# W_k and W_v staged as f32 in W_q's buffers and cast by VectorE, squares of the last rows ahead, W_o scaled in halves

## What was changed

SyncE loads W_k and then W_v in eight f32 pieces of 512 KB each into W_q's two f32 staging buffers, as the pieces of W_q (for W_k) or of W_k (for W_v) in them have been cast; VectorE casts all sixteen, before its first slot. TensorE waits for these casts in place of GpSimd's loads. GpSimd's loads of the second x tile wait for the sixth cast, and the four small constant loads stand behind the pieces in SyncE's order. W_o is scaled in two halves, with the second three slots later, and each half of the projection waits for its own. ScalarE takes the first half-row squares of the last four row tiles ahead of the full squares of the four before them, and VectorE takes the reciprocals of those four inside the work of the first of the last row tiles.

```
     d_yr, d_y, d_yl = sems("d_yr", ROWS), sems("d_y", ROWS), sem("d_yl")
 
     v_ms, g_wo = sem("v_ms"), sem("g_wo")
+    v_wkv, d_stage = sem("v_wkv"), sems("d_stage", 8)
     p_qkv, a_qe, v_ks = sem("p_qkv"), sem("a_qe"), sem("v_ks")
     p_sc, v_m, p_upd, v_st, g_st, v_z = (sem("p_sc"), sem("v_m"), sem("p_upd"), sem("v_st"),
                                          sem("g_st"), sem("v_z"))
...
                         ).then_inc(d_x0[i], 16)
             for hf in range(2):
                 sp_wq(e, hf, i)
+        for m, Wd in [(0, wkT_d), (1, wvT_d)]:
+            for j in range(8):
+                sp_stage(e, m, j, Wd)
         for dst, src in [(nw_col, nw_d), (mask, mask_d), (identf, identf_d), (bfc_sb, bfc_d)]:
             e.dma_start(out=dst[:], in_=src).then_inc(d_const, 16)
         for n in range(NG):
...
         e.dma_start(out=wq_f32[hf][:, i * 1024:i * 1024 + 1024],
                     in_=wqT_d[hf, :, i * 1024:i * 1024 + 1024]).then_inc(d_wq[4 * hf + i], 16)
 
+    def staged(j):
+        return wq_f32[j % 2][:, j // 2 * 1024:j // 2 * 1024 + 1024]
+
+    def sp_stage(e, m, j, Wd):
+
+        if m == 0:
+            e.wait_ge(v_wq if j % 2 else a_wq, j // 2 + 1)
+        else:
+            e.wait_ge(v_wkv, j + 1)
+        e.dma_start(out=staged(j), in_=Wd[j // 4, :, 1024 * (j % 4):1024 * (j % 4) + 1024]
+                    ).then_inc(d_stage[j], 16)
+
     def wq_half(hf, i):
         return WqT[:, hf * 4096 + i * 1024:hf * 4096 + i * 1024 + 1024]
 
     def sp_jobs(e, n):
         if n == W0 - 4:
-            e.wait_ge(v_wq, 4)
+            e.wait_ge(v_wkv, 16)
             for r in range(NRING):
                 sp_ring(e, r)
         for j in wmax_at(n):
...
 
 
     def gpsimd_prog(e):
-        for i in range(3):
+        for i in range(2):
             e.wait_ge(d_x0[i], 16)
             e.wait_ge(d_wq[i], 16)
             e.wait_ge(d_wq[4 + i], 16)
-        pool_weight(e, 1, WkT, wkT_d)
-        pool_weight(e, 2, WvT, wvT_d)
+        e.wait_ge(v_wkv, 6)
         for i in range(3):
             pool_xf(e, 1, i)
         for n in range(NG):
...
                 pool_jobs(e, n)
                 if s == 3 and c + 1 < NCH:
                     pool_state(e, c)
+                if n == NG + NS + 3:
+                    pool_wo(e, 1)
                 if n == NG:
                     e.wait_ge(p_qkv, NG)
                     pool_weight(e, 3, WoT, woT_d)
                     e.dma_start(out=loraN[0:48, :], in_=afcN_d).then_inc(d_lora, 16)
                     e.dma_start(out=loraW[64:112, :], in_=aprojN_d).then_inc(d_lora, 16)
                 if n == NG + NS:
-                    pool_wo(e)
+                    pool_wo(e, 0)
                 if s == 2 and c >= 3:
                     pool_x1(e, c - 3)
         for i in range(4):
...
                 e.dma_start(out=Wbuf[:, at], in_=Wd[hf, :, 2048 * i:2048 * i + 2048]
                             ).then_inc(d_w[2 * m + hf], 16)
 
-    def pool_wo(e):
+    def pool_wo(e, hf):
 
         e.wait_ge(d_const, 64)
-        e.wait_ge(d_w[6], 32)
-        e.wait_ge(d_w[7], 32)
-        for h in range(H):
+        e.wait_ge(d_w[6 + hf], 32)
+        for h in range(4 * hf, 4 * hf + 4):
             e.tensor_scalar(WoT[:, h * D:(h + 1) * D], WoT[:, h * D:(h + 1) * D], nw_col[:], 0.0,
                             OP.mult, OP.add).then_inc(g_wo, 1)
 
...
         if g == 0 and t > 0:
             e.wait_ge(d_xf[t % 2], 48 * ((t + 1) // 2))
         if t == 0 and g in (8, 12):
-            e.wait_ge(d_w[g // 4], 32)
+            e.wait_ge(v_wkv, g - 4)
         if t == 0 and g in (16, 20):
-            e.wait_ge(d_w[g // 4], 32)
+            e.wait_ge(v_wkv, g - 4)
         pq = wait_bank(e, ("q", n)) if part[0] == 0 else bank_of(("q", n))
         xf = x_fm[t % 2]
         for dc in range(*part):
...
     def pe_wo(e, c, hf):
         if hf == 0:
             e.wait_ge(d_oT[c % 2], 16 * (c // 2 + 1))
-            if c == 0:
-                e.wait_ge(g_wo, H)
+        if c == 0:
+            e.wait_ge(g_wo, 4 * hf + 4)
         po = wait_bank(e, ("w", 2 * c + hf))
         for h in range(H):
             mm = e.matmul(po[:], o2f_sb[c % 2][:, h * 128:h * 128 + 128],
...
 
     def dve_var2(e, gr):
         e.wait_ge(v_mn, gr + 1)
-        e.wait_ge(a_s2, gr + 1)
+        e.wait_ge(a_s2, gr + 1 if gr < NCH - ROWS else gr + 5)
         e.scalar_tensor_tensor(R2(4, gr), R2(2, gr), R2(2, gr), R2(3, gr),
                                OP.mult, OP.subtract).then_inc(v_var, 1)
 
...
         e.tensor_scalar(R2(2, gr), R2(0, gr), R2(1, gr), -1.0 / D, OP.add, OP.mult
                         ).then_inc(v_mn, 1)
         e.wait_ge(v_mn, NCH - 4 + 2 * r + 1)
-        e.wait_ge(a_s2, NCH - 4 + r + 1)
+        e.wait_ge(a_s2, NCH - 8 + r + 1)
         e.scalar_tensor_tensor(R2(6, gr), R2(2, gr), R2(2, gr), R2(3, gr),
                                OP.mult, OP.subtract).then_inc(v_mn, 1)
+        if r == 0:
+            for first in range(NCH - ROWS, NCH - 4):
+                dve_norm(e, first)
         e.wait_ge(v_mn, NCH - 4 + 2 * r + 2)
         e.wait_ge(a_s2, NCH + r + 1)
         e.tensor_tensor(R2(4, gr), R2(6, gr), R2(7, gr), OP.subtract).then_inc(v_var, 1)
...
             e.wait_ge(d_wq[4 + i], 16)
             e.tensor_copy(wq_half(1, i), wq_hi[:, i * 1024:i * 1024 + 1024]).then_inc(v_wq, 1)
         e.wait_ge(v_ms, 10)
+        for m, Wbuf in [(0, WkT), (1, WvT)]:
+            for j in range(8):
+                e.wait_ge(d_stage[j], 16 * (m + 1))
+                e.tensor_copy(Wbuf[:, 1024 * j:1024 * j + 1024], staged(j)).then_inc(v_wkv, 1)
         for n in range(NG):
             dve_slot(e, n)
         for c in range(NCH + 3):
...
                 for gr in range(ROWS * t, ROWS * t + 4):
                     dve_var2(e, gr)
                 for gr in range(ROWS * t, ROWS * t + 4):
-                    dve_norm(e, gr)
+                    if t < NT2 - 1:
+                        dve_norm(e, gr)
 
 
     def act_fill(e, f):
...
 
                 e.wait_ge(p_o, CPT * (t - 1))
                 e.wait_ge(v_ks, 8 * (t - 1))
+            if n == NG:
+                e.wait_ge(v_wkv, 16)
             e.wait_ge(p_qkv, n + 1)
             src = q_bank(n) if n < H else bank_of(("q", n))[:]
             e.copy(qkv_dst(n), src.rearrange("p (c x) -> p c x", x=128)
...
         t, r = gr // ROWS, gr % ROWS
         e.wait_ge(v_up, o_no(t, 5, r) if r < 4 else o_no(t, 6, r - 4))
         if gr > 0:
-            e.wait_ge(a_s2, gr)
+            e.wait_ge(a_s2, gr if gr < NCH - ROWS else gr + 4)
         e.activation(junk[:], xr[r][:], AF.Square, scale=float(D) ** -0.5,
                      accum_out=R2(3, gr)).then_inc(a_s2, 1)
 
...
         col, r = 1 - i // 4, i % 4
         gr = NCH - 4 + r
         e.wait_ge(v_up, o_no(NT2 - 1, 4 if col else 6, r))
-        e.wait_ge(a_s2, NCH - 4 + i)
+        e.wait_ge(a_s2, NCH - 8 + i if i < 4 else NCH - 4 + i)
         e.activation(junk[:, 0:512], xr[gr % ROWS][:, col * 512:col * 512 + 512], AF.Square,
                      scale=float(D) ** -0.5, accum_out=R2(3 if col else 7, gr)).then_inc(a_s2, 1)
 
...
                         act_std(e, gr)
                 for kind in GELUS:
                     act_f(e, t, i, kind)
+            if t == NT2 - 1:
+                for r in range(4):
+                    act_half(e, r)
             for gr in range(ROWS * t, ROWS * t + 4):
                 act_square(e, gr)
             for gr in range(ROWS * t, ROWS * t + 4):
                 act_std(e, gr)
-        for r in range(4):
-            act_half(e, r)
         act_last(e)
 
     with nc.Block() as block:
```

## What the kernel has to compute

```
# x: (8, 8192, 1024) f32, one sequence per core; D = 1024, H = 8 heads of 128
q, k, v = x @ Wq.T, x @ Wk.T, x @ Wv.T            # per head
o  = causal linear attention in chunks of 64       # (q k^T * tril) v + q state, no softmax
o  = o / max(|sum(q * cumsum(k))|, 1)
x1 = layernorm(x + rmsnorm(o, norm_w) @ Wo.T)
h  = gelu(x1 @ fake_quant(W_fc).T + b_fc + 2 * (x1 @ A_fc.T) @ B_fc.T)      # 4096 wide
y  = layernorm(x1 + h @ fake_quant(W_proj).T + b_proj + 2 * (h @ A_proj.T) @ B_proj.T)
```

## The kernel as it stood

| what | us |
|---|---|
| measured, median of 3 | 2640.25 (2639.68 to 3020.71) |
| the profiled execution, its time | 2640.26 |
| its span, slowest core (all: 2630.2 to 2638.7) | 2638.7 |
| TensorE matmuls busy | 2594.8 (98%) |
| VectorE, ScalarE, GpSimd busy | 1669.0, 982.3, 595.3 |
| TensorE waits, first pieces of W_q (4 waits) | 14.2 |
| TensorE waits, W_k (1 wait) | 4.8 |
| granted clock, as a share of full speed, 30 to 34 us | 1.00 |
| granted clock, 34 to 38 us | 0.64 |

### Profiler output for the unedited kernel

One profiled execution on the slowest core, in us unless ns is written; L12 is line 12 of the kernel. 1 busy time (PEld: TensorE's weight loads), 2 busy tenths in 40 slices (PEclk: granted clock), 3 DMA queues, 4 the chain that ended last, 5 costly groups with the idle time before them and its releaser, 6 DMA issues.

```text
span 2638.7 us, 43313 instructions; the slowest of 8 cores (2630.2 to 2638.7 us)
## 1 busy us (share of the span) xinstructions
PE 2594.8 (98%) x13478; PEld 1224.2 (46%) x13478; DVE 1669.0 (63%) x2914; ACT 982.3 (37%) x1706; POOL 595.3 (23%) x593
## 2 busy tenths in 40 slices
PE   7999999999999999999999999999999999999998
PEld 3455554444444445444444444444444444444443
DVE  2688887888778875464664664664664664664663
ACT  2333333333333334750540640541631631522622
POOL 1323333444444443230110210210110210200301
PEclk9999999999999999999999999999999999999999
DMA  9999998999999998685765775764875865864742
GB/s 193 189 243 251 246 248 203 254 253 253 220 244 246 243 225 217 155 248 196 234 194 192 224 204 188 229 212 179 243 209 172 246 217 169 244 210 162 240 175 94
DMA packets 370830, 564.88 MB, mean 214 GB/s; under 512 B 214624, under 2 KB 290528, under 8 KB 354176
## 3 DMA queue, kind: packets, MB, share of 16 engines
q1 hardware_dynamic: 337568, 451.78, 64.3%
q0 software_dynamic: 32896, 110.08, 14.0%
q10 hardware_dynamic: 144, 0.26, 0.0%
HBM read 418.89 MB, written 115.34 MB: 202 GB/s over the span
## 4 chain that ended last, share of the span: by engine, by line
PE 92%; DVE 3%; DMA 2%; issue 1%; SPq 1%; ACT 1%; DVEq 0%; POOL 0%; ACTq 0%; POOLq 0%
PE pB L973 29%; PE pB L946 27%; PE pR L721 15%; PE pR L806 8%; PE pR L726 6%; PE pR L892 2%; PE pS L782 1%; PE pA L791 1%; PE pA L794 1%; DMA wst<-wfcT 1%; PE pA L765 1%; DVE ksum L1013 1%; PE pS L837 1%; DMA wq_hi<-wqT 1%; SPq L535 0%
## 5 line engine op out<-in xcount | busy, mean ns | idle before, releaser
L973 PE MATMUL pB<-ring,h_sb 128*128 128x512 bf16 x3520 | 761.0, 379 | 0.0
L946 PE MATMUL pB<-x,ring 128*128 128x512 bf16 x3360 | 726.7, 379 | 0.8 <-ACT s1b L1437 0.8
L973 PEld LDWEIGHTS pB<-ring,h_sb 128*128 128x128 bf16 x3520 | 344.3, 98 | 415.4
L946 PEld LDWEIGHTS pB<-x,ring 128*128 128x128 bf16 x3360 | 328.7, 98 | 397.5 <-issue 2.8
L1255 DVE SCALAR_TENSOR_TENSOR xr<-pB,svm,xr 128x512 f32<-128x512 f32 x224 | 168.1, 751 | 343.7 <-PE pB L973 343.7
L1509 ACT ACTIVATE junk<-xr 128x1024 bf16<-128x1024 f32 x60 | 63.4, 1057 | 678.8 <-DVE xr L1255 678.8
L704 POOL DMA_DIRECT2D y<-xr x63 | 34.7, 552 | 965.4 <-DVE xr L1278 954.6
L806 PE MATMUL pR<-WoT,o2f 128*128 128x512 bf16 x1024 | 243.4, 381 | 1.3 <-ACT k_sb L1462 0.8
L721 PE MATMUL pR<-x_fm,WkT 128*128 128x512 bf16 x1024 | 236.5, 381 | 4.8 <-DMA WkT<-wkT 4.8
L726 PE MATMUL pR<-WvT,x_fm 128*128 128x512 bf16 x1024 | 234.3, 380 | 0.1
L721 PE MATMUL pR<-x_fm,WqT 128*128 128x512 bf16 x960 | 220.7, 379 | 0.0
(11 more groups left out here) (121 smaller groups left out, 2823.7 us busy)
## 6 DMA issues: line engine op xcount, KB each, us to landing
ring<-wpq SPq DMA_DIRECT2D x112, 1024.0 KB, 6.8
ring<-wf SPq DMA_DIRECT2D x120, 896.0 KB, 9.4
xr<-x SPq DMA_DIRECT2D x64, 512.0 KB, 7.7
wst<-wfcT SPq DMA_DIRECT2D x64, 512.0 KB, 6.3
x1s<-xr POOLq DMA_DIRECT2D x64, 512.0 KB, 6.9
wst<-wprojT SPq DMA_DIRECT2D x64, 512.0 KB, 6.7
xr<-x1s SPq DMA_DIRECT2D x64, 512.0 KB, 12.0
y<-xr POOLq DMA_DIRECT2D x63, 512.0 KB, 6.3
```

Of the source, the lines that this page charges most:

```text
L946: mm = e.matmul(bank[:], piece[:, 896 * kc + 128 * m:896 * kc + 128 * m + 128], x2[:, 2048 * xb + 512 * kc:2048 * xb + 512 * kc + 512], st ...
L973: mm = e.matmul(banks[r][:], h_sb[:, at:at + 128], piece[:, 512 * k:512 * k + 512], start=(p in (1, 2, 5) and hf == 0 and k == 0), stop=(h ...
```

## On the chip

Run time stayed within half a per cent, up by 0.35%.

The change made the kernel slower: 2645.66 us (median of 14 executions) against 2638.99 us (14 executions), which is 0.25% more; the ratio over the executions is 1.0035 with a 95% interval of 1.0021 to 1.0050. The profiled execution took 2642.14 us, the lowest of the 14, with a span of 2640.6 us on its slowest core.

A forecast was written before the change was run, and what follows sets the result against it. The prediction took TensorE to bound the kernel over the whole span, with gains only where it waits: 2640.25 - 0.5 (start) - 0.7 (first output projection) - 2.8 (end) = 2636.2 us, range 2632 to 2643 us.

The forecast's parts named there:

- The later pieces arrive about as fast as TensorE uses them: At the start, after the first half of W_k: later weight pieces were claimed to keep pace with TensorE; no separate size given.
- the strongest way to a slower time: GpSimd's x loads take half the DMA time amid W_k and W_v pieces; two 3.5 us stalls, about 2643 us.
- The start on W_k: At the start: W_k's first-half pieces follow in SyncE's queue, so TensorE starts slightly earlier; a gain of 0.5 us.
- W_o in halves: At the first output projection: removes a wait of 0.80 us and part of the state copy's; a gain of 0.7 us.
- The end: After TensorE's last matmul: earlier squares and later reciprocals move each link forward by roughly 3 us; taken as 2.8 us.
- the slow clock behind TensorE's gap ahead of W_k: At the start: the slow clock stays, as a TensorE gap of four microseconds remains.

## Afterwards

### Why the prediction was wrong

It forecast 2636.2 us, a small gain, with 2632 to 2643 us as the range; 2645.66 us was measured, 0.25% above the 2638.99 us of the kernel before.

**The main cause.** The second x tile, loaded by GpSimd, was released while SyncE's W_v pieces were in flight. Two queues then shared the DMA, and the tile needed last took the time of the weights needed first. On the slowest core two pieces of W_v came after 5.8 and 4.9 us instead of 1.3 to 1.9 us. From the first to the eighth cast W_v took 18.4 us in the mean of the cores, against 11.1 us when the x loads were held back until all of it was cast. The difference of 7.3 us is close to what the x tile needs by itself, an estimate of 6.6 us from its 2 MB read as f32 at the 320 GB/s of the loads before. TensorE waited for W_v on every core, 4.0 us in the mean, where it had not waited at all. With the slow clock behind these waits, 0.8 us in the mean, it reached the second tile 4.9 us later (68.94 against 64.05 us in the mean of the cores). With W_v alone given back to GpSimd, ahead of x in one queue and released at the same moment, TensorE reached the second tile at 65.08 us against 69.55 us for the change beside it, and the time fell from 2647.5 us to 2641.3 and 2643.9 us. With the x tile loaded earlier still, the stall moved to W_k (13.8 us on the slowest core, 2655.72 us); with it loaded after all of W_v, the waits for W_v were gone and a wait of about 2 us for x came instead.

**"The later pieces arrive about as fast as TensorE uses them"** is the step that failed. It took the pace of one queue by itself and left out x, which had to pass in the same time. The prediction named this collision as the strongest way to a slower time and priced it at 2643 us: two stalls of 3.5 us, one at the second half of W_k and one at the first of W_v. The collision came, but the stalls came a stage later, at the two halves of W_v, since the first pieces of W_v (three on the slowest core) still arrived at the old pace after the x loads had been asked for. The mistake was to hold it for the less likely case, though the code showed the x loads released at the sixth of sixteen casts, with ten pieces still to come.

**The start on W_k: a gain of 0.5 us.** No gain is shown. The first profile has 0.25 us in the mean (34.30 against 34.55 us), but in the five profiled executions that load W_k through SyncE from the same moment the mean lay at 34.3, 34.5, 35.4, 35.7 and 35.9 us, and in the two that load it through GpSimd at 34.3 and 34.6 us. The latest core, which matters more to this metric than a mean, started at 37.3 to 38.2 us in the five and at 35.3 and 35.5 us in the two. The view that the transfers and not the issuing engine set this start fits; the forecast left out that the cores would drift apart. What spreads them was not tried.

**W_o in halves: a gain of 0.7 us.** Wrong in sign, as far as one profile of each kernel shows. The wait of 0.80 us at the first projection, which the forecast priced, stood on one of the eight cores of before only, with 0.2 us on a second: there was at most 0.1 us in the mean to win. And GpSimd came 12 us earlier to its next x load, which then went ahead of what SyncE loads for VectorE. With the old loading put back, and only the halves of W_o and the early squares kept, the kernel was no faster than before (2641.9 against 2639.6 us, ratio 1.0000, 0.9967 to 1.0032), though its end had become 1.4 us shorter: TensorE's wait for the causal mask, which VectorE applies, had grown from 1.6 to 3.8 us in the mean. In the change itself that wait was 0.9 us, and 1.7 us when it was measured again, so this part adds little to its loss; why it is shorter there was not tried.

**The end: a gain of 2.8 us.** The mechanism was right. The early half-row squares took away VectorE's wait of 2.23 us for ScalarE, and the last stores were asked for 2.7 us earlier (18.92 against 21.58 us after the last matmuls began). Mis-sized was what comes behind: the end itself moved 1.3 us only (25.30 against 26.57 us), as the stores of the last rows now fall together and the last two need 3.7 and 4.3 us instead of 2.1 and 2.3.

**The clock.** The forecast that the slow clock behind TensorE's gap ahead of W_k stays was right, and there are more such gaps now. The granted clock was 0.50 of full speed (1.2 GHz) between 35 and 39 us, behind a gap of 5.85 us, and 0.73 between 63 and 67 us behind the second wait for W_v; there 32 matmuls took 8.75 us instead of 7.07. The forecast had no such term for W_v.

### What to carry to other kernels

When a load moves to another engine's queue, list everything else in flight at that time in the order in which it is needed: inside one queue that order holds, between two queues it is lost, and a late tile can hold up an early one. Releasing the late tile after everything else loses as well, since it then pays its whole time from request to landing; what took the waits away was to put both into one queue, as the kernel before had them, and that did not beat the kernel before. A step that shortens the work of an engine which also issues transfers moves those transfers too, so look at what they will run into, and at the end of a kernel count the stores that will meet.

### What the runs showed of the hardware

- Eight pieces of W_v of 512 KB each took 10.8 to 11.7 us from the first cast to the last with no x load beside them, and 18.2 to 18.7 us beside GpSimd's casting load of x (8 cores each). On core 1 of the change, 1 MB of W_v landed in the 10.7 us from its third cast to its fifth. The three x loads, 1 MB as written in bf16 and 2 MB as read in f32, were asked for from 41.3 us on there; the first two landed 13.1 us (median) after their requests and the third 17.3 us. The Trainium skill, "DMA: Bandwidth & Descriptors", section "Queues, rings and completion order", says that each DMA engine takes turns between the queues that have work for it, a packet at a time. The trace agrees as far as it goes: neither load held the other up altogether.
- A load that GpSimd issues with a cast in the transfer reads nearly as fast as a plain one. Before, the DMA wrote 152 to 166 GB/s of bf16 between 30 and 42 us at a DMA share of 1.0 and more, thus by estimate read about 320 GB/s of f32, twice what it wrote; in the change, SyncE's plain loads moved 313 to 363 GB/s between 31 and 43 us. The same skill page, section "Issuing engines are not separate DMA queues", says that issuing from several engines saves only the time to issue. The trace agrees in that the start on W_k gained nothing from the change of engine: 34.3 to 35.9 us in the mean with SyncE's loads, 34.3 and 34.6 us with GpSimd's.
- The x tile's last load took 8.0 to 11.9 us to land on the eight cores even when it was asked for after all the weights had landed, and 16.3 to 18.3 us in the change.
